# One core, windowed attention and a mixture of experts: a new issue order for the attention stages on four engines

**Profiler page.** One profiled execution on the slowest core, in us unless ns is written; L12 is line 12 of the kernel. 1 busy time (PEld: TensorE's weight loads), 2 busy tenths in 40 slices (PEclk: granted clock), 3 DMA queues, 4 the chain that ended last, 5 costly groups with the idle time before them and its releaser, 6 DMA issues.

```text
span 456.8 us, 8103 instructions
## 1 busy us (share of the span) xinstructions
PE 370.1 (81%) x2330; PEld 297.1 (65%) x2330; DVE 283.4 (62%) x843; ACT 199.9 (44%) x408; POOL 260.1 (57%) x296
## 2 busy tenths in 40 slices
PE   1845998999898889405399999999999999999800
PEld 1312565776676778304288888888888888788700
DVE  2666779799999987489554444444444444444245
ACT  3743433543232332239055555555555555455400
POOL 3543696685494561139536666666666666666300
PEclk9977798999998999756599999999999999999965
DMA  8462110002202200100101111111111111111079
GB/s 226 104 180 103 47 30 18 0 2 71 69 2 69 63 21 19 41 24 0 30 24 49 48 48 48 48 48 47 48 48 48 48 48 47 42 48 48 29 239 318
DMA packets 26951, 28.44 MB, mean 62 GB/s; under 512 B 3680, under 2 KB 21344, under 8 KB 26912
## 3 DMA queue, kind: packets, MB, share of 16 engines
q1 hardware_dynamic: 21520, 17.75, 13.5%
q0 software_dynamic: 4544, 9.39, 7.4%
q10 hardware_dynamic: 848, 0.80, 0.7%
HBM read 18.98 MB, written 8.95 MB: 61 GB/s over the span
## 4 chain that ended last, share of the span: by engine, by line
PE 60%; DVE 23%; DMA 5%; issue 4%; POOL 3%; ACT 3%; SPq 1%; DVEq 0%; POOLq 0%; ACTq 0%
PE ps_att L1102 13%; PE ps_fw L1093 6%; PE ps_att L1011 5%; PE ps_proj L948 4%; PE ps_proj L1084 4%; PE ps_exp L1084 3%; PE ps_exp L1086 3%; PE ps_proj L1085 3%; PE ps_exp L1085 3%; PE ps_proj L1086 3%; DVE values L778 3%; DVE attn_mem L704 3%; DVE attn_mem L857 2%; DMA xn_mem<-token_rows,slot_meta 2%; PE ps_exp L1002 2%
## 5 line engine op out<-in xcount | busy, mean ns | idle before, releaser
L461 POOL DMA_INDIRECT parts<-values,slot_meta x71 | 69.9, 985 | 51.7 <-ACT values L611 50.7
L454 POOL DMA_INDIRECT xn_mem<-token_rows,slot_meta x71 | 69.2, 975 | 26.8 <-issue 21.0
L908 DVE TENSOR_TENSOR soft_b<-soft_a,ps_exp 128x512 f32<-128x512 f32 x71 | 48.8, 688 | 53.5 <-ACT soft_a L598 48.4
L1102 PE MATMUL ps_att<-w_sb,hidT 128*128 x568 | 75.2, 275 | 0.6 <-ACT values L611 0.5
L1102 PEld LDWEIGHTS ps_att<-w_sb,hidT 128*128 128x128 f32 x568 | 69.0, 192 | 0.9 <-issue 0.9
L1011 PEld LDWEIGHTS ps_att<-wo_sb,values 128*128 128x128 f32 x448 | 57.2, 196 | 14.6 <-DVE values L778 7.7
L1011 PE MATMUL ps_att<-wo_sb,values 128*128 128x128 f32 x448 | 61.0, 283 | 3.3 <-DVE values L778 3.0
L598 ACT ACTIVATE soft_a<-ps_proj 128x512 f32<-128x512 f32 x71 | 42.5, 598 | 45.1 <-PE ps_proj L1086 45.1
L604 ACT COPY hidT<-ps_fw 128x512 f32<-128x512 f32 x71 | 41.6, 585 | 38.0 <-PE ps_fw L1093 37.9
L888 DVE CAST hi_mem<-ps_tr 128x128 fp32r<-128x128 f32 x71 | 20.7, 291 | 51.1 <-PE ps_tr L1069 51.1
L778 DVE TENSOR_TENSOR values<-ps_exp,attn_mem 128x512 f32<-128x512 f32 x56 | 37.2, 682 | 14.1 <-PE ps_exp L1003 13.8
(11 more groups left out here) (143 smaller groups left out, 690.7 us busy)
## 6 DMA issues: line engine op xcount, KB each, us to landing
w_raw_mem<-in_w SPq DMA_DIRECT2D x16, 256.0 KB, 3.6
attn_mem<-parts SPq DMA_DIRECT2D x8, 512.0 KB, 7.4
token_rows<-x2n SPq DMA_DIRECT2D x8, 260.0 KB, 3.5
x_tok<-in_x SPq DMA_DIRECT2D x8, 256.0 KB, 6.0
out_y<-x_tok SPq DMA_DIRECT2D x8, 256.0 KB, 5.3
xn_mem<-token_rows,slot_meta POOLq DMA_INDIRECT x71, 2.5
parts<-values,slot_meta POOLq DMA_INDIRECT x71, 2.3
w_raw_mem<-in_conn ACTq DMA_DIRECT2D x1, 504.9 KB, 7.5
```

Of the source, the lines that this page charges most:

```text
L454: nc.gpsimd.indirect_dma_start(out=xg[r], out_offset=None, in_=token_rows[:, :], in_offset=bass.IndirectOffsetOnAxis(ap=slot_meta[:, s, 0: ...
L461: nc.gpsimd.indirect_dma_start(out=parts[:, :], out_offset=bass.IndirectOffsetOnAxis(ap=slot_meta[:, s, 2:3].bitcast(U32), axis=0), in_=y[ ...
L908: nc.vector.tensor_tensor(hid[:, r % 2, :], sil[:, r % 2, :], ps_up[r % 2][:], ALU.mult).then_inc(hid_ready, 1)
L1102: last = nc.tensor.matmul(ps_y[:, 0:D], hidT[:, r % 2, j * P:(j + 1) * P], w2_sb[:, bass.ds(e, 1), j, :].rearrange("p a d -> p (a d)"), st ...
```

**Timings so far.**

| | before |
|---|---|
| median of three runs | 460.26 us |
| profiled execution, its time | 458.67 us |
| profiled execution, its span | 456.8 us |
| PE busy | 370.1 us (81%) |
| DVE busy | 283.4 us (62%) |
| ACT busy | 199.9 us (44%) |
| POOL busy | 260.1 us (57%) |
| last `residual` (L785) on the chain starts | 182.99 us |
| mean granted clock of PE | 0.912 |

**Computes.**

```python
x = L0_attn_x                                  # (4, 1024, 128)
n = layernorm(x)
Q, K, V = (heads(n @ w.T) for w in (wq, wk, wv))          # 16 heads of 8
scores = einsum('bhld,bhlwd->bhlw', Q, window(K)) / sqrt(8)   # 7 places
fw = softmax(scores) * conn                    # conn: 7 x 16, from a small MLP of the weights
fw = fw / (fw.sum(-1) + 1e-9)
x = x + einsum('bhlw,bhlwd->bhld', fw, window(V)) @ wo.T + bo
n = layernorm(x)
probs = softmax(n @ gate_w + gate_b); top_w, top_idx = top_k(probs, 2)
h = silu(n @ w1[e]) * (n @ w3[e])              # for the two experts e of a token
x = x + sum(top_w * (h @ w2[e]))
```

**Modification.** The single loop over `STEPS = range(-6, NC + 2)` becomes three on each of the four compute engines: `FILL` for the steps in which attention starts, `STEADY` for six steps, `DRAIN` for the last ones, each with an order of its own. Some stages also get another lead: for example, GpSimd issues `qk`, `weigh`, `ln1`, `ln2` and `add_bias` one or two chunks further ahead, ScalarE issues `ln2` and `ln1` one chunk later and the copies of the expert weights (`w_hi_out`) two chunks later, and VectorE issues `weights` one chunk later and `ln1` one chunk earlier. The stages themselves, their waits and the work after the loops are unchanged. (`NC` is 8; the orders of the last steps on GpSimd and ScalarE are cut here.)

```diff
--- before.py
+++ after.py
@@ -290,7 +290,9 @@
 
-        STEPS = range(-6, NC + 2)
+        FILL = range(-9, 0)
+        STEADY = range(6)
+        DRAIN = range(6, NC + 4)
 
         def tile_steps(first, last, stages):
 
@@ -420,16 +422,36 @@
                 nc.gpsimd.tensor_tensor(w_lo[:, m, c, :], w_raw[:, n % 4, :], w_hi[:, m, c, :].bitcast(F32),
                                         ALU.subtract).then_inc(w_split, 1)
 
-            for i in STEPS:
-                on(qk, i + 2, 3)
-                on(ln2, i - 1)
-                on(weigh, i + 1)
-                on(qk, i + 2, 5)
-                on(qk, i + 2, 6)
-                on(ln1, i + 6)
-                on(add_bias, i + 1)
+            for i in FILL:
+                on(ln1, i + 7)
+                on(weigh, i + 2)
+                on(qk, i + 3, 6)
+                on(qk, i + 4, 3)
+                on(add_bias, i + 2)
                 on(split_w, i + 1, 0)
                 on(split_w, i + 1, 1)
+                on(qk, i + 4, 5)
+                on(ln2, i)
+            for i in STEADY:
+                on(qk, i + 3, 6)
+                on(weigh, i + 2)
+                on(ln1, i + 7)
+                on(qk, i + 4, 3)
+                on(ln2, i)
+                on(qk, i + 4, 5)
+                on(split_w, i + 1, 0)
+                on(add_bias, i + 2)
+                on(split_w, i + 1, 1)
+            for i in DRAIN:
...
 
             pool.wait_ge(places_ready, 1)
@@ -558,23 +580,45 @@
                     act.wait_ge(w_loaded[n % 4], 16 * (n // 4 + 1))
                     nc.scalar.copy(w_hi[:, n % 2, n // 2, :], w_raw[:, n % 4, :]).then_inc(w_hi_ready, 1)
 
-            for i in STEPS:
-                on(scoresT_out, i + 1)
+            for i in FILL:
+                on(ln1, i + 5)
+                on(gap_out, i - 2)
+                on(exp, i + 1)
+                on(ln2, i - 2)
+                on(w_hi_out, i - 1)
                 on(qkv_out, i + 4)
                 on(x2nT_out, i - 2)
-                on(exp, i + 1)
-                on(w_hi_out, i + 1)
-                on(gap_out, i - 2)
+                on(scoresT_out, i + 2)
+                if i == -5:
+                    connect_1()
                 on(xnT_out, i + 5)
                 on(fwT_out, i + 1)
-                on(ln2, i - 1)
-                on(ln1, i + 6)
-                if i == -5:
-                    connect_1()
+                if i == -3:
+                    connect_3()
                 if i == -4:
                     connect_2()
-                if i == -2:
-                    connect_3()
+            for i in STEADY:
+                on(ln2, i - 2)
+                on(w_hi_out, i - 1)
+                on(qkv_out, i + 4)
+                on(ln1, i + 5)
+                on(exp, i + 1)
+                on(x2nT_out, i - 2)
+                on(gap_out, i - 2)
+                on(fwT_out, i + 1)
+                on(xnT_out, i + 5)
+                on(scoresT_out, i + 2)
+            for i in DRAIN:
...
 
             act.wait_ge(places_ready, 1)
@@ -791,36 +835,83 @@
                     dve.wait_ge(x2n_ready, c - 1)
                 measure(xs, stats2, moments2[:, c % 2], ln2_stats, c)
 
-            for i in STEPS:
+            for i in FILL:
+                on(pvs, i, 0)
+                on(gate, i - 2)
+                on(qk, i + 2, 1)
+                on(pvs, i, 6)
+                if i == -5:
+                    connect_1()
+                if i == -3:
+                    connect_3()
                 if i == -1:
                     connect_6()
-                for w in range(WIN):
-                    on(pvs, i, w)
-                    on(qk, i + 2 + (w + QLEAD) // WIN, (w + QLEAD) % WIN)
-                    if w == 0:
-                        on(residual, i - 1)
-                        on(ln2, i - 1)
-                    if w == 1:
-                        on(ln1, i + 6)
-                        on(softmax_a, i + 1)
-                    if w == 4:
-                        on(softmax_b, i + 1)
-                        on(gate, i - 2)
-                    if w == 5:
-                        on(choices, i - 2)
-                    if w == 6:
-                        on(weights, i - 2)
-                on(fwT_rest, i + 1)
-                if i == -5:
-                    connect_1()
+                on(softmax_a, i + 1)
+                on(qk, i + 2, 2)
+                if i == -3:
+                    consts()
+                on(qk, i + 2, 4)
+                if i == -3:
+                    connect_4()
+                on(softmax_b, i + 1)
+                on(pvs, i, 4)
+                on(pvs, i, 1)
                 if i == -4:
                     connect_2()
-                if i == -3:
-                    connect_3()
-                    consts()
+                on(pvs, i, 2)
+                on(weights, i - 3)
+                on(choices, i - 2)
                 if i == -2:
-                    connect_4()
                     connect_5()
+                on(ln1, i + 7)
+                on(pvs, i, 5)
+                on(fwT_rest, i + 1)
+                on(residual, i - 1)
+                on(qk, i + 3, 0)
+                on(ln2, i - 1)
+                on(pvs, i, 3)
+            for i in STEADY:
+                on(qk, i + 2, 1)
+                on(qk, i + 2, 2)
+                on(qk, i + 2, 4)
+                on(residual, i - 1)
+                on(weights, i - 3)
+                on(pvs, i, 0)
+                on(softmax_a, i + 1)
+                on(pvs, i, 1)
+                on(pvs, i, 2)
+                on(ln2, i - 1)
+                on(pvs, i, 3)
+                on(pvs, i, 4)
+                on(softmax_b, i + 1)
+                on(qk, i + 3, 0)
+                on(gate, i - 2)
+                on(pvs, i, 5)
+                on(pvs, i, 6)
+                on(fwT_rest, i + 1)
+                on(ln1, i + 7)
+                on(choices, i - 2)
+            for i in DRAIN:
+                on(weights, i - 3)
+                on(residual, i - 1)
+                on(qk, i + 2, 2)
+                on(pvs, i, 0)
+                on(ln1, i + 7)
+                on(softmax_a, i + 1)
+                on(qk, i + 2, 4)
+                on(pvs, i, 1)
+                on(pvs, i, 2)
+                on(ln2, i - 1)
+                on(pvs, i, 3)
+                on(qk, i + 2, 1)
+                on(pvs, i, 4)
+                on(softmax_b, i + 1)
+                on(gate, i - 2)
+                on(pvs, i, 5)
+                on(pvs, i, 6)
+                on(choices, i - 2)
+                on(fwT_rest, i + 1)
+                on(qk, i + 3, 0)
 
             dve.wait_ge(counted, 1)
@@ -1013,32 +1104,79 @@
                                             skip_group_check=True)
                 last.then_inc(wo_done, 1)
 
-            for i in STEPS:
+            for i in FILL:
+                on(out_part, i, 5)
                 if i == -1:
                     turn_conn()
+                on(turn_scores, i + 1)
+                on(spread_w, i, 0)
+                on(project, i + 4)
+                on(spread_w, i, 5)
+                on(spread_w, i, 2)
+                on(out_part, i, 0)
+                if i == -3:
+                    connect()
+                on(turn2, i - 2)
+                on(out_part, i, 6)
+                on(score, i + 2, range(FIRSTS))
+                on(out_part, i, 4)
+                on(choose, i - 2)
+                on(spread_w, i, 1)
+                on(out_part, i, 2)
+                on(out_part, i, 1)
+                on(score, i + 2, range(FIRSTS, WIN))
+                on(spread_w, i, 6)
+                on(turn, i + 5)
+                on(turn_fw, i + 1)
+                on(spread_w, i, 3)
+                on(spread_w, i, 4)
+                on(out_part, i, 3)
+            for i in STEADY:
+                on(turn_scores, i + 1)
+                on(project, i + 4)
                 on(spread_w, i, 0)
                 on(spread_w, i, 1)
+                on(score, i + 2, range(FIRSTS))
+                on(spread_w, i, 2)
+                on(turn2, i - 2)
+                on(out_part, i, 0)
+                on(turn, i + 5)
+                on(spread_w, i, 3)
+                on(spread_w, i, 4)
+                on(out_part, i, 1)
+                on(out_part, i, 2)
+                on(choose, i - 2)
+                on(out_part, i, 3)
+                on(spread_w, i, 5)
+                on(score, i + 2, range(FIRSTS, WIN))
+                on(spread_w, i, 6)
+                on(turn_fw, i + 1)
+                on(out_part, i, 4)
+                on(out_part, i, 5)
+                on(out_part, i, 6)
+            for i in DRAIN:
+                on(turn_scores, i + 1)
+                on(spread_w, i, 0)
+                on(spread_w, i, 1)
+                on(turn2, i - 2)
+                on(spread_w, i, 2)
+                on(out_part, i, 0)
+                on(score, i + 2, range(FIRSTS, WIN))
+                on(spread_w, i, 3)
```

(33 more changed lines are left out.)

**Effect.** New time over old: 0.966, so faster.

The changed kernel takes 444.56 us (median of four runs, 444.07 to 444.98) against 460.25 us: a ratio of 0.966 with a 95% interval of 0.964 to 0.968, or 15.7 us. The profiled execution of after took 444.89 us, with a span of 443.0 us against 456.8 us.

A forecast was written before the change was run, and what follows sets the result against it. The prediction took VectorE's busy share, near 16.6 us a step, as the floor of attention's steady steps. It took 5 us there and 3 us in the fill, nothing in the drain: 460.3 less 8 is 452 us, range 443 to 461.

The forecast's parts named there:

- three terms: Attention only: 5 us for six steady steps, 3 us for the fill, nothing for the drain.
- the larger term: Six steady attention steps: work placed in the round trip between VectorE and TensorE wins about 0.8 us each, 5 us.
- The fill: Start of attention: issuing the connection weights' chain a step earlier shortens TensorE's 6.1 us weight-load wait; 3 us.
- The steady steps: Six attention steps of 18.1 us: both engines get work while `pvs` waits for TensorE; about 0.8 us each, 5 us.
- The floor of 16.6 us a step: Steady attention steps: VectorE's unchanged work sets this minimum, so no order wins more than about 1.5 us of each.
- The drain: Last three steps of attention: short of work rather than of order, so nothing was counted.

**Why the prediction was right, and where it was wrong.**

The forecast was faster, 452 us within 443 to 461, and the time was 444.56 us: the way was right and the range held it, near its lower end. The gain was 15.7 us instead of 8, and of its three terms one failed in its mechanism, one was mis-sized, and one, taken as nothing, was a loss. That the range held is in part luck: the larger term rested on a wait that did not shrink where it was looked for, and gains that no term held made up for it.

**The main cause is the new fill**, the order of the steps in which attention starts. With the new fill and the old order behind it the kernel was 10.4 us faster (ratio 0.977, interval 0.972 to 0.983). With the old fill and the new order behind it, it was 5.1 us faster (0.989, 0.983 to 0.995), of which the trace shows 2.4 us at the last residual. In the changed kernel the last residual comes 14.6 us earlier: 6.1 us of it are won up to the end of the fill, 6.1 us in the two steps behind it, and 2.4 us in all the rest of attention.

**The fill was taken at 3 us, and was 6.1 us to its end; this term was mis-sized.** The argument was a wait of TensorE's weight load, 6.1 us, for the connection weights, whose chain (exponential, sum and product) the change issues a step earlier. The mechanism was right and its size nearly: the chain issued a step earlier in the kernel before ended the fill 3.2 us earlier, and put back late in the changed kernel it ended the fill 4.1 us and the last residual 4.8 us later (ratio 0.980 against 0.966). What the term left out is the rest of the fill. TensorE stood 4.3 us before the turn of the connection weights and 3.9 us before the first turn of the softmax, and it ran at half its clock, 1.2 of 2.4 GHz: at 0.50 from 28 to 36 us, which began ahead of the first of these waits, after it had been busy for 1.84 of 4 us, and at 0.63 and 0.51 in the 8 us from 44 us. A third fall, to 0.60 from 76 to 80 us, came in the second step behind the fill, after a wait of 1.8 us. The first two steps so ran at a mean of 0.89. With the new fill they ran at 1.00 and, in the old order, took 32.2 instead of 36.3 us. These are 4.1 us that no term of the sum held.

The Trainium skill ("TensorE: Matmul & The Clock Gate", "Part 1: The HAM clock gate") states that the throttled clock, at half rate, is the default state and that activity releases it. The trace agrees on the way back: in the kernel before TensorE was busy for all of 36 to 40 us, and the clock, 0.50 until 36 us, was 1.00 from 40 us. At the start it shows two things: the granted clock reads 1.00 at the first matmuls of both kernels, but their first four transposes took 1.09 us and the next four 0.60 to 0.62 us.

This takes the orders of three engines together. TensorE's new fill with the early chain gave a ratio of 1.003; TensorE then stood 4.2 us before a copy of ScalarE and 3.8 us before a product of GpSimd, and the fill ended at 50.13 us. With ScalarE's as well the fill ended at 41.97 us, and the ratio was 0.989; with VectorE's too it was 0.980, and GpSimd's own new fill added nothing that could be measured (0.977).

**The steady steps, six of them, were taken at 5 us, by filling the wait of VectorE's products with the spread weights (`pvs`) for TensorE; that step failed.** The six steps became 12.0 us shorter, but not by this. In the first two the wait fell from 5.4 to 0.7 us, but with the old fill and the new order it was still 5.0 us, and with the new fill and the old order 2.0 us: it went mostly with the fill. Where the pipeline is full (steps 2 to 5) the wait was 4.3 us before and 4.2 us after. The gain there, 5.9 us, has two other sources. One is that VectorE's products of two SBUF operands no longer run beside GpSimd's bursts: `qk`, the products of queries and shifted keys, fell from 1026 to 682 ns and the softmax product from 1110 to 625 ns. The other is work that now stands behind these steps: the choice of the experts for chunk 3 (the stages `choices` and `weights`), 3.0 us of VectorE before. VectorE's busy time fell from 66.45 to 59.52 us, while its idle time rose by 1.1 us. With GpSimd's weight splits left out of the old order `qk` fell to 837 ns, and these steps from 72.15 to 68.00 us, with a drain as long as before. The clock is not the source: with the new fill and the old order it was 1.00 in these steps, and they took 72.56 us. The floor of 16.6 us a step, from VectorE's busy share, was therefore none: it took VectorE's durations as fixed work, and they were not. After the change VectorE was busy for 14.9 us a step, and the residuals of chunks 0 and 4 came 15.9 us a step apart.

The Trainium skill ("SBUF — State Buffer", "Who interferes with whom") says that a VectorE instruction with two SBUF inputs contends with a GpSimd instruction that reads SBUF, and that one with at most one SBUF input, outside the 2-port modes, does not. The trace agrees: `pvs`, whose other input is in PSUM, took 680 ns before and 681 ns after.

**The drain, the last steps of attention, was counted as nothing; it lost 3.5 us.** From the end of step 5 to the last residual it took 26.93 us before and 30.40 us after, with VectorE busy for 20.67 and 27.33 us. Part of what the steady steps won is work that was put off: `weights` is issued one chunk later and `choices` ends the step, so that for chunk 3 both, 4.4 us now, stand in the drain ahead of the residual and the next `pvs`. TensorE waited 3.7 us for `pvs` there, and its clock was 0.57 from 144 to 148 us, where the drain before was at 1.00. With the old order behind the new fill the drain was 26.95 us. Steps 2 to 5 and the drain together won 2.4 us.

What stays open: how much of the 4.1 us of the first two steps is the clock itself, and how much the stages that stand further ahead when the fill ends. They took 36.3 us at a mean clock of 0.89 and 32.2 to 32.7 us at 1.00 in the same old order, but no run changed the clock alone; without GpSimd's weight splits they took 32.2 us at 0.98 behind the old fill as well. How much of the drain's loss is the fall of its clock is open too.

**What to carry to other kernels.**

A fill is worth an order of its own: follow the busiest engine through it, count every stretch in which it stands and the clock that it is granted behind it, and move the stages of all engines that feed it together, since one engine's new order alone can take back what another change has won. Before a busy share is taken as a floor, compare the duration of the same instruction in different places; where it grows beside another engine's burst, the order can shorten the work itself. Look at the last steps too: a stage put off from the steady steps comes back where nothing hides it, and a mark that such a stage crosses makes the steady steps look better than they are.

**What the hardware showed that was not expected.**

Even tiny instructions of VectorE stretch beside GpSimd's tensor operations: in the drain of the changed kernel the addition of one to 128x4 values (L811) took 1222 ns on average, and in 60 to 180 us of the kernel before 158 ns in the median. Each of the three long ones began while a GpSimd operation ran and ended with it; the first took 1.24 us from 140.56 us, beside GpSimd's 1.32 us from 140.45 us. GpSimd pays as well: its `qk` took 1344 ns on average in steps 2 to 5 of the old order and 1163 ns in those of the new one.
